# A four-batch convolution-attention block on one core: maxima in pairs, and a fold of output halves by DMA, GpSimd and transposes

## The chip, the core and the metric

The kernel runs on one core of one Trainium2 chip. TensorE (PE; its weight loads are PEld), VectorE (DVE), ScalarE (ACT) and GpSimd (POOL) run their own instruction streams and meet at semaphores; SyncE (SP) issues all the DMAs. The metric is the device time of one execution in microseconds (us); smaller is better.

## What is computed

The reference normalizes `x` (4 batches, 512 channels, 64 x 32 = 2048 positions) by groups, and runs one attention block on it, with a residual to `x`. Cut to what matters:

```python
xn = _layernorm(xp, gamma1, beta1)             # over the 512 channels, per position
q, k, v = jnp.split(xn @ w_qkv + b_qkv, 3, axis=-1)   # 8 heads of 64
scores = jnp.einsum('bhqd,bhkd->bhqk', q, k) * scale
attn = jax.nn.softmax(scores, axis=-1)
o = jnp.einsum('bhqk,bhkd->bhqd', attn, v)
o = _layernorm(o, gamma2, beta2) @ w_out + b_out + xn
return x + o
```

## The kernel before

Each factor of a product is split into a high part and a remainder, both in fp32r tiles, so a product is two or three matmuls. The four batches run one after the other; `x` is normalized at the start and, for the next batch, beside the last projection.

Within a batch there is a **slot** per head: 8 slots, 0 to 7. Slots come in pairs, an even head (`slot.odd` = 0) and an odd one, since the v projection serves two heads. A slot has 32 **units** (`u` = 0 to 31), 8 for each block `q` of 512 queries; a unit takes 256 keys. All engines walk the same units, each through a function `unit(slot, u)` of its own, in the order of its code:

- TensorE: 4 matmuls of scores (`scores`, L1051, L1052), then 4 of probabilities times v for the unit two before (`probs_times_v`, L1032, L1033; `LAG` = 2), then side work by a table, then 2 matmuls of scores for the maxima of a later block (`scores_for_max`, L1003). The side work: the next head's q and k projection in units 0 to 14 (`QK_PROJ`, 4 matmuls in three units of every four, L986), the next pair's v projection (`V_PROJ`, 6 matmuls a unit, units 24 to 27 of even and 16 to 19 of odd slots), and four transposes of v (`V_TURN`, L995, every other unit, 16 to 22 in even and 24 to 30 in odd slots). Slot 6 has no v projection, slot 7 no projection and no transposes, and maxima only up to unit 19. A unit without side work is called light below.
- ScalarE: two exponentials (L546) and the high part of the probabilities, `ph` (L550).
- GpSimd: the remainder `pl = probs - ph` (L437), one instruction a unit. The product of a unit needs its `pl`.
- VectorE: two additions to the running denominators (`sum_block`, L705, L709), and two maxima over 512 scores (`reduce_max`, L687), one after each addition.

The product with v comes out as 128 rows: 64 from v's high part, 64 from its remainder. After the last unit of a block they have to be added, turned to rows by query, and divided. That is the **fold** at `u` = 2, 10, 18, 26 (`FOLD`): ScalarE copies the product to `ot` (`take_output`, L524); TensorE multiplies each 128 columns of `ot` by a 128 x 64 matrix `fold` of two identities (L1015), which turns and adds at once, and the denominators by ones (L1016), all into bank 4, which is also the first bank of the maxima; VectorE takes the reciprocal and multiplies (`take_fold`, L718, L723). TensorE's next matmul for maxima waits for that (`o_ready`). In slot 7 the blocks go straight to `ob`, where the second layer norm reads them.

The maxima use two banks (4 and 5), one per matmul, with a semaphore each (`mx_free`). Before the first unit of a batch, 24 maxima are taken ahead (`PRO_MX`), with nothing else on TensorE but v's transposes.

SyncE issues from one hardware queue, in the order of its code: `store_heads` after each fold, `distribute` (6 DMAs of 128 KB, staged q and k), `max_row` (4 small DMAs, `NM_TURN`), the weights of a later head (`LOAD_QK`, `LOAD_V`, at unit 16), and in slot 7 the output weights (2 MB) and the seven other heads of `o` (`LOAD_OB` at unit 5, 3.5 MB).

Of the kernel before, what the change touches and what calls it, by code (L numbers as in the profile page):

```python
# [21 lines left out]
ALU = mybir.AluOpType  # L22
# [3 lines left out]
P = 128  # L26
BATCH, C, T = 4, 512, 2048
HEADS = 8
# [37 lines left out]
OUT_STATS = {20: (0, (0, 1)), 21: (1, (0, 1)), 28: (2, (0,)), 29: (2, (1,))}  # L66
# [6 lines left out]
OPEN = 4  # L73
# [16 lines left out]
PRO_TURN = {1 + 3 * t: t for t in range(NT)}  # L90
# [40 lines left out]
def program(nc, x, w_qkv, b_qkv, w_out, b_out, gamma1, beta1, gamma2, beta2, out):  # L131
# [11 lines left out]
    with ctx:  # L143
# [36 lines left out]
        ot = sb("ot", [P, W])  # L180
        rs = sb("rs", [P, 2, W])
        o_st = sb("o_st", [P, 2, 4, DH])
        nm4 = sb("nm4", [P, 2, 4, NT])
# [4 lines left out]
        fold = sb("fold", [P, DH])  # L188
# [28 lines left out]
        const_set, const_ready, fold_ready, par_in = sem("const_set"), sem("const_ready"), sem("fold_ready"), sem("par_in")  # L217
# [18 lines left out]
        mx_full, mx_free = sem("mx_full"), [sem("mx_free0"), sem("mx_free1")]  # L236
# [6 lines left out]
        fold_full = sem("fold_full")  # L243
# [16 lines left out]
        def _(sp):  # L260
# [90 lines left out]

            def beside(b, p, slot, u):
                s, b_h = slot.odd, p * 2 + slot.odd
                if not slot.has_next:
                    beside_last(b, slot, u)
                if u in FOLD and not (slot.first and u == LAG) and (slot.has_next or FOLD[u] < 0):
                    q = FOLD[u]
                    store_heads(b, b_h + (-1 if q < 0 else 0), slot.h + (-1 if q < 0 else 0), q % NT)
# [12 lines left out]
            def batch(b, final=False):  # L371
# [19 lines left out]
                for slot, u in turn(b, HEADS // 2 - 1, last_pair=True):  # L391
                    beside(b, HEADS // 2 - 1, slot, u)

# [25 lines left out]
        def _(pool):  # L419
# [12 lines left out]

            def unit(slot, u):

                pool.wait_ge(ph_ready, slot.units + (u + 1))
# [22 lines left out]
            def batch(b, final=False):  # L458
# [19 lines left out]
                for slot, u in turn(b, HEADS // 2 - 1, last_pair=True):  # L478
                    unit(slot, u)
                if not final:  # L480
# [10 lines left out]
        def _(act):  # L491
# [34 lines left out]
            def unit(slot, u, b=None):  # L526
                s = slot.odd

                if u in FOLD and not (slot.first and u == LAG):
                    take_output(slot, FOLD[u])  # L530
# [126 lines left out]
        def _(dve):  # L657
# [22 lines left out]
            def reduce_max(h, q, step, base, half, n):  # L680

                dve.wait_ge(mx_full, base + (n + 1))
# [3 lines left out]
                if step == 4 * NT - 1:  # L689
                    for parity in range(2):  # L690
                        dve.wait_ge(mx_free[parity], half + (n + 2 - parity) // 2)
# [19 lines left out]
            def take_fold(h, q, stores, direct=False, bank=BANK_FOLD):  # L711
# [5 lines left out]
                src = ps[:, bank, 0:4 * (DH + 1)].rearrange("p (t c) -> p t c", c=DH + 1)  # L717
                nc.vector.reciprocal(rden[:, :], src[:, :, DH]).then_inc(rden_ready, 1)  # L718
# [4 lines left out]
                nc.vector.tensor_tensor(dest, src[:, :, 0:DH],  # L723
# [91 lines left out]
            def unit(slot, u):  # L815
# [8 lines left out]
                folds = u in FOLD and not (slot.first and u == LAG)  # L824
                for i in range(2):
                    if i == 0 or not folds:
                        sum_block(slot, u, i)
                    if i == 0 and folds:
                        sum_block(slot, u, 1)
                        q = FOLD[u]  # L830
                        if q < 0:
                            take_fold(slot.h - 1, NT - 1, slot.stores - 16 * NT // 2)
                        else:
                            take_fold(slot.h, q, slot.stores, direct=not slot.has_next)
                    if steps:
                        ahead, q, step = steps[i]
# [441 lines left out]
```

## Time and profile before

| | us |
|---|---|
| runs (median) | 3842.66, 3846.55, 10012.75 (3846.55) |
| the profiled execution | 3845.16 |
| its span, first to last instruction | 3843.3 |
| PE busy, share of the span | 3613.7, 94% |
| DVE | 3241.8, 84% |
| POOL | 2663.9, 69% |
| ACT | 2595.0, 68% |

The span is the profiled execution's own; 1.9 us lie around it. The ends of matmuls are modelled, so how far TensorE is from its limit is read from the distance of one matmul's start to the next one's. Busy shares are means over stages; each stage has its own limit. Line numbers are those of the kernel before.

### The profile page before, as it was taken

How to read it: one execution, taken by the hardware profiler on the slowest of the kernel's cores; microseconds unless marked ns; L12 is line 12 of the kernel's file. 1: busy time of each engine (PE TensorE's matmuls, PEld its weight loads, DVE VectorE, ACT ScalarE, POOL GpSimd, SP SyncE). 2: the span in 40 equal slices, each digit the busy share in tenths (PEclk: the TensorE clock that was granted, in tenths of full speed). 3: DMA queues.
4: the chain of work that ended last, by engine and by line, in shares of the span. 5: the costliest groups of instructions: out<-in, count | busy, mean ns of one | idle time of the engine just before them, and what ended most of it. 6: DMA issues, size and time to landing. Idle time of an engine off the chain costs nothing. (4 is left out here: it accounts for less than half of the span.)

```text
span 3843.3 us, 62339 instructions
## 1 busy us (share of the span) xinstructions
PE 3613.7 (94%) x16432; PEld 2862.2 (74%) x16432; DVE 3241.8 (84%) x5438; ACT 2595.0 (68%) x3802; POOL 2663.9 (69%) x1104
## 2 busy tenths in 40 slices
PE   3999999998899999999889999999988999999988
PEld 1788888876578888887657888787765888888866
DVE  6888888888888888888978888888887888888885
ACT  2577777777367777777636777777753777777774
POOL 5577777776367777777556777777835777777772
PEclk8999999999899999999989999999998999999999
DMA  5222212212422221222242222221223222222122
GB/s 217 61 45 45 47 39 50 42 43 100 134 61 45 48 42 37 48 45 74 79 126 48 45 50 45 50 44 40 76 89 103 49 45 50 45 49 45 39 75 77
DMA packets 326332, 239.48 MB, mean 62 GB/s; under 512 B 225616, under 2 KB 250192, under 8 KB 322896
## 3 DMA queue, kind: packets, MB, share of 16 engines
q1 hardware_dynamic: 325968, 235.29, 24.0%
q8 instruction: 147, 2.41, 0.3%
q14 instruction: 217, 1.78, 0.2%
HBM read 86.02 MB, written 56.62 MB: 37 GB/s over the span
## 5 line engine op out<-in xcount | busy, mean ns | idle before, releaser
L437 POOL TENSOR_TENSOR pl<-probs,ph 128x1024 fp32r<-128x1024 f32 x1024 | 2448.2, 2402 | 837.7 <-ACT ph L550 829.5
L687 DVE TENSOR_REDUCE nm<-ps 128x1 f32<-128x512 f32 x2048 | 1386.5, 683 | 330.4 <-PE ps L1003 326.5
L546 ACT ACTIVATE probs<-ps 128x512 f32<-128x512 f32 x2048 | 1110.3, 594 | 399.3 <-PE ps L1052 375.7
L550 ACT ACTIVATE ph<-probs 128x1024 fp32r<-128x1024 f32 x1024 | 1086.0, 1061 | 298.5 <-PE ps L1033 290.5
L1032 PE MATMUL ps<-ph,v_hl 128*128 128x512 f32 x2048 | 821.7, 401 | 32.6 <-POOL pl L437 17.2
L1051 PE MATMUL ps<-q_hh,k_hl 128*128 128x512 f32 x2048 | 814.8, 398 | 19.7 <-ACT probs L546 19.4
L1052 PE MATMUL ps<-q_lm,k_h 128*128 128x512 f32 x2048 | 810.2, 396 | 0.0
L1033 PE MATMUL ps<-pl,v_hl 128*128 128x512 f32 x2048 | 805.9, 394 | 0.0
L1003 PE MATMUL ps<-k_hl,q_hh 128*128 128x512 f32 x2048 | 697.8, 415 | 39.4 <-DVE nm L687 14.9
L709 DVE TENSOR_TENSOR ps<-ps,probs 128x512 f32<-128x512 f32 x896 | 619.2, 691 | 8.3
L705 DVE TENSOR_TENSOR ps<-ps,probs 128x512 f32<-128x512 f32 x896 | 619.4, 691 | 7.3 <-ACT probs L546 5.1
L986 PE MATMUL ps<-xh,w_halves 128*128 128x512 f32 x1536 | 506.0, 399 | 27.4 <-DVE xl L877 27.4
L1003 PEld LDWEIGHTS ps<-k_hl,q_hh 128*128 128x128 f32 x2048 | 378.4, 190 | 204.8 <-DVE nm L687 96.6
L1032 PEld LDWEIGHTS ps<-ph,v_hl 128*128 128x128 f32 x2048 | 389.3, 190 | 166.9 <-POOL pl L437 55.6
L1051 PEld LDWEIGHTS ps<-q_hh,k_hl 128*128 128x128 f32 x2048 | 389.6, 190 | 95.5 <-ACT probs L546 26.6
L1052 PEld LDWEIGHTS ps<-q_lm,k_h 128*128 128x128 f32 x2048 | 390.1, 190 | 83.9
L1033 PEld LDWEIGHTS ps<-pl,v_hl 128*128 128x128 f32 x2048 | 389.0, 190 | 77.2
L986 PEld LDWEIGHTS ps<-xh,w_halves 128*128 128x128 f32 x1536 | 293.7, 193 | 94.4 <-issue 25.8
L986 PE MATMUL ps<-xl,w_halves 128*128 128x512 f32 x768 | 308.6, 402 | 0.0
L1015 PE MATMUL ps<-fold,ot 128*128 128x64 f32 x1024 | 201.2, 278 | 0.0
L1015 PEld LDWEIGHTS ps<-fold,ot 128*128 128x128 f32 x1024 | 164.7, 191 | 10.3
L1016 PE MATMUL ps<-ones,acc 128*128 128x1 f32 x1024 | 171.1, 236 | 0.0
(102 smaller groups left out, 2736.4 us busy)
## 6 DMA issues: line engine op xcount, KB each, us to landing
q_hh<-rs SPq DMA_DIRECT2D x224, 128.0 KB, 2.3
k_hl<-rs SPq DMA_DIRECT2D x224, 128.0 KB, 2.4
xb<-in_x_dram SPq DMA_DIRECT2D x16, 1024.0 KB, 8.0
w_halves<-w_scratch SPq DMA_DIRECT2D x128, 128.0 KB, 2.7
z_scratch<-xb SPq DMA_DIRECT2D x16, 1024.0 KB, 4.5
vt<-z_scratch SPq DMA_DIRECT2D x64, 256.0 KB, 3.0
out_dram<-vt SPq DMA_DIRECT2D x64, 256.0 KB, 3.2
k_h<-rs SPq DMA_DIRECT2D x112, 128.0 KB, 2.4
```

Of the source, the lines that this page charges most:

```text
L437: nc.gpsimd.tensor_tensor(pl[:, u % 2, :], probs[:, u % 2, :], ph[:, u % 2, :], ALU.subtract).then_inc(pl_ready, 1)
L546: e = nc.scalar.activation(probs[:, u % 2, i * W:(i + 1) * W], ps[:, BANK_S[(2 * u + i + 64 * s) % 3], :], ACT.Exp, scale=SCALE).then_inc( ...
L550: nc.scalar.activation(ph[:, u % 2, :], probs[:, u % 2, :], ACT.Copy).then_inc(ph_ready, 1)
L687: nc.vector.tensor_reduce(nm4[:, q % 2, i, kc:kc + 1], ps[:, BANK_MX[n % 2], :], op=ALU.max, axis=AX.X, negate=True).then_inc(mx_free[n % ...
L705: nc.vector.tensor_tensor(total, total, p, ALU.add).then_inc(acc_step, 1)
L709: nc.vector.tensor_tensor(into, total, p, ALU.add).then_inc(acc_ready, 1)
L986: last = nc.tensor.matmul(ps[:, bank, :], a[:, k, :], x[:, k, w], start=(i == 0), stop=(i == len(terms) - 1))
L1003: nc.tensor.matmul(ps[:, BANK_MX[n % 2], :], q_hh[s][:, qs:qs + P], k_hl[s][:, kc * W:(kc + 1) * W], start=True, stop=True).then_inc(mx_fu ...
L1032: nc.tensor.matmul(ps[:, BANK_PV, :], v, ph[:, u % 2, i * W:(i + 1) * W], start=(j == 0 and i == 0), stop=False)
L1033: last = nc.tensor.matmul(ps[:, BANK_PV, :], v, pl[:, u % 2, i * W:(i + 1) * W], start=False, stop=(j == UPB - 1 and i == 1))
L1051: nc.tensor.matmul(ps[:, bank, :], k_hl[s][:, k], q_hh[s][:, w], start=True, stop=False)
L1052: nc.tensor.matmul(ps[:, bank, :], k_h1[s][:, k], q_lm[s][:, w], start=False, stop=True).then_inc(s_ready, 1)
```

## The change

Five things change.

1. **Maxima in pairs.** TensorE issues both matmuls for maxima behind one wait, and VectorE takes the maximum over both banks, 1024 scores, in one instruction, after both additions. Ahead of the first unit of a batch the pairs alternate between banks 4, 5 and 6, 7.
2. **Halves aligned by a DMA and added by GpSimd.** `take_output` stays at units 2, 10, 18, 26 (`TAKE`). SyncE then copies the lower 64 rows of `ot` to `ot_low` (128 KB), and GpSimd adds them to the upper rows, ahead of the next unit's `pl`.
3. **The fold three units on**, at units 5, 13, 21, 29, by four 128 x 128 transposes whose outputs overlap: the right half of each is overwritten by the next.
4. **Loads moved.** `LOAD_QK` from unit 16 to 21, `LOAD_V` from 16 to 6, `LOAD_OB` from 5 to 8.
5. **At the batch's end** the last fold stands behind the second block of the output projection instead of the first.

```diff
-LOAD_QK, LOAD_V = 16, 16
+LOAD_QK, LOAD_V = 21, 6
-FOLD = {UPB * n + LAG: n - 1 for n in range(NT)}
+TAKE = {UPB * n + LAG: n - 1 for n in range(NT)}
+FOLD = {UPB * n + LAG + 3: n - 1 for n in range(NT)}
-LOAD_OB, LOAD_Z = 5, 14
+LOAD_OB, LOAD_Z = 8, 14
-OPEN = 4
+OPEN = 6
+BANK_PRO = [4, 6]
...
+            def bring_low(slot, q):
+
+                sp.wait_ge(ot_ready, slot.h * NT + (q + 1))
+                sp.dma_start(ot_low[:, :], ot[DH:P, :]).then_inc(low_in, 16)
+
             def beside(b, p, slot, u):
                 s, b_h = slot.odd, p * 2 + slot.odd
+                if u in TAKE and not (slot.first and TAKE[u] < 0):
+                    bring_low(slot, TAKE[u])
...
+            def add_halves(slot, q):
+
+                pool.wait_ge(low_in, slot.h * (16 * NT) + 16 * (q + 1))
+                nc.gpsimd.tensor_tensor(ot[0:DH, :], ot[0:DH, :], ot_low[:, :], ALU.add).then_inc(both_ready, 1)
+
             def unit(slot, u):
 
+                if u - 1 in TAKE and not (slot.first and TAKE[u - 1] < 0):
+                    add_halves(slot, TAKE[u - 1])
                 pool.wait_ge(ph_ready, slot.units + (u + 1))
...
-                nc.vector.tensor_reduce(nm4[:, q % 2, i, kc:kc + 1], ps[:, BANK_MX[n % 2], :], op=ALU.max, axis=AX.X,
-                                        negate=True).then_inc(mx_free[n % 2], 1)
+                scores = ps[:, first_bank:first_bank + 2, :].rearrange("p a w -> p (a w)")
+                nc.vector.tensor_reduce(nm4[:, q % 2, i, kc // 2:kc // 2 + 1], scores, op=ALU.max, axis=AX.X,
+                                        negate=True).then_inc(mx_free, 1)
...
+                sum_block(slot, u, 0)
+                if folds:
...
+                        take_fold(slot.h, q, slot.stores, direct=not slot.has_next)
+                sum_block(slot, u, 1)
+                if steps:
+                    ahead, q, step = steps[0]
+                    reduce_max(slot.h + ahead, q, step, slot.mx, slot.mx_half, u)
...
-                pe.wait_ge(ot_ready, slot.h * NT + (q + 1))
+                pe.wait_ge(both_ready, slot.h * NT + (q + 1))
                 pe.wait_ge(acc_ready, slot.units + (q + 1) * UPB)
                 for i in range(4):
-                    o, w = i * (DH + 1), slice(i * P, (i + 1) * P)
-                    nc.tensor.matmul(ps[:, bank, o:o + DH], ot[:, w], fold[:, :], start=True, stop=True)
-                    last = nc.tensor.matmul(ps[:, bank, o + DH:o + DH + 1], acc[:, q % 2, w], ones[:, :],
+                    w = slice(i * P, (i + 1) * P)
+                    nc.tensor.transpose(ps[:, bank, i * DH:i * DH + P], ot[:, w], ident[:, :])
+                    last = nc.tensor.matmul(ps[:, bank, 5 * DH + i:5 * DH + i + 1], acc[:, q % 2, w], ones[:, :],
                                             start=True, stop=True)
...
-                        if (t, c) == (0, 0):
+                        if (t, c) == (0, 1):
                             fold_output(after, -1, bank=BANK_ACC)
```

How instructions move, at three places. First TensorE in an even slot: before, the fold of unit 18, with v's transposes (L995) between it and the matmuls for maxima (L1003). The rows run from the unit's last product with v.

```order
L1033 MATMUL ps<-pl,v_hl 128x512
L1060 REGISTER_ALU
L1015 MATMUL ps<-fold,ot 128x64 [waits acc_ready,ot_ready,mx_free0]
L1016 MATMUL ps<-ones,acc 128x1
...
L995 MATMUL ps<-ident,vt 128x128 [waits vt_ready,v_lo]
L995 MATMUL ps<-ident,vt 128x128 x3
L1003 MATMUL ps<-k_hl0,q_hh0 128x512 [waits mx_free0,o_ready]
L1003 MATMUL ps<-k_hl0,q_hh0 128x512 [waits mx_free1]
```

The same fold of the changed kernel stands in unit 21, which has no transposes (L1030 is the transpose of the fold, L1018 a matmul for maxima).

```order
L1048 MATMUL ps<-pl,v_hl 128x512
L1075 REGISTER_ALU
L1030 MATMUL ps<-ident,ot 128x128 [waits acc_ready,both_ready,mx_free]
L1031 MATMUL ps<-ones,acc 128x1
...
L1018 MATMUL ps<-k_hl1,q_hh1 128x512 [waits mx_free,o_ready]
L1018 MATMUL ps<-k_hl1,q_hh1 128x512
L1063 REGISTER_ALU
L1066 MATMUL ps<-q_hh0,k_hl0 128x512 [waits e_ready]
```

The matmul for maxima, which waits for VectorE's `o_ready`, now follows the fold's last matmul directly. Second, GpSimd of the changed kernel around a block's end; before, the `pl` instructions follow each other.

```order
L454 TENSOR_TENSOR pl<-probs,ph 128x1024 [waits pv_done,ph_ready]
L445 ISA
L446 TENSOR_TENSOR ot<-ot,ot_low 64x512 [waits low_in]
L452 REGISTER_ALU
L454 TENSOR_TENSOR pl<-probs,ph 128x1024 [waits pv_done,ph_ready]
```

The addition stands ahead of the next unit's `pl`, and holds it back if the DMA's `low_in` is late. Third, SyncE in slot 7 of the changed kernel: the store of the head before, the loads of slot 7, and the copy of the lower half for block 0.

```order
L314 DMA o_scratch<-o_st 128x4x64
L319 REGISTER_ALU
L320 DMA v_hl<-wo_scratch 128x2048 [waits pv_done]
L321 DMA w_halves<-wo_scratch 128x2048
L323 ISA
L325 DMA ob<-o_scratch 128x4x448 [waits o_out1,o_out0]
L325 DMA ob<-o_scratch 128x4x448 x3
L357 DMA ot_low<-ot 64x512 [waits ot_ready]
L310 DMA q_lm<-nm 1x128x1 [waits nm_ready]
```

Before, nothing of block 0 of slot 7 passed through the queue behind these loads but the small rows of maxima (L310 here).

## Rows read from the trace of the kernel before

**Rows 1.** The page: busy time and share of the span, by engine.
```profile
PE 3613.7 (94%) x16432; PEld 2862.2 (74%) x16432; DVE 3241.8 (84%) x5438; ACT 2595.0 (68%) x3802; POOL 2663.9 (69%) x1104
```

**Rows 2.** Windows: length, busy PE, PEld, DVE, ACT, POOL (instructions), granted clock, DMA share, GB/s.
```profile
1502.73:1505.90 3.17, 3.17 (x15) 2.63 (x14) 2.49 (x5) 2.15 (x3) 2.54 (x2) 1.00 0.10 1
...
1771.80:1775.20 3.40, 3.40 (x9) 2.65 (x8) 1.95 (x3) 1.19 (x2) 0.52 (x1) 0.50 0.22 43
```

**Rows 3.** Timeline, a fold ahead of projection matmuls: start, length, engine, line, instruction.
```profile
1293.39 0.30 PEld L1015 LDWEIGHTS ps<-fold,ot 128*128 128x128 f32 x2
...
1293.84 0.30 PEld L1015 LDWEIGHTS ps<-fold,ot 128*128 128x128 f32 x2
...
1294.76 0.48 PE L986 MATMUL ps<-xl,w_halves 128*128 128x512 f32 x1
...
1295.76 0.70 PE L1003 MATMUL ps<-k_hl,q_hh 128*128 128x512 f32 x2
```

**Rows 4.** Timeline, unit 18 of an even slot: a fold ahead of transposes.
```profile
1341.25 0.40 PE L1051 MATMUL ps<-q_hh,k_hl 128*128 128x512 f32 x1
...
1342.52 0.50 PE L1032 MATMUL ps<-ph,v_hl 128*128 128x512 f32 x1 [0.17 <-ACT ot L524]
...
1344.94 2.37 POOL L437 TENSOR_TENSOR pl<-probs,ph 128x1024 fp32r<-128x1024 f32 x1 [0.48 <-ACT ph L550]
...
1345.25 0.63 PE L995 MATMUL ps<-ident,vt 128*128 128x128 f32 x4
...
1346.12 0.73 PE L1003 MATMUL ps<-k_hl,q_hh 128*128 128x512 f32 x2 [0.24 <-DVE o_st L723]
```

**Rows 5.** Timeline of PE, unit 26 of slot 6: a fold with nothing behind it.
```profile
1770.07 0.33 PE L1016 MATMUL ps<-ones,acc 128*128 128x1 f32 x2
1771.23 0.79 PE L1003 MATMUL ps<-k_hl,q_hh 128*128 128x512 f32 x2 [0.82 <-DVE o_st L723]
1771.82 0.63 PE L1051 MATMUL ps<-q_hh,k_hl 128*128 128x512 f32 x1
...
1775.67 0.39 PE L1051 MATMUL ps<-q_hh,k_hl 128*128 128x512 f32 x1
```

**Rows 6.** Groups by line: instruction, count, busy us, mean ns, idle us before and releaser.
```profile
L437 POOL TENSOR_TENSOR pl<-probs,ph 128x1024 fp32r<-128x1024 f32 x1024 | 2448.2, 2402 | 837.7 <-ACT ph L550 829.5 <-PE ps L1033 1.3
...
L1015 PE MATMUL ps<-fold,ot 128*128 128x64 f32 x1024 | 201.2, 278 | 0.0
...
L995 PE MATMUL ps<-ident,vt 128*128 128x128 f32 x512 | 77.6, 274 | 0.0
...
L849 DVE TENSOR_TENSOR gb<-gb,ps 128x2048 f32<-128x2048 f32 x16 | 36.5, 2283 | 21.4 <-PE ps L1151 21.4
...
L445 POOL TENSOR_TENSOR sq<-sq 128x512 f32<-128x512 f32 x8 | 12.2, 1526 | 0.6
L445 POOL TENSOR_TENSOR probs<-probs 128x512 f32<-128x512 f32 x8 | 10.6, 1322 | 0.6
```

**Rows 7.** Timeline of DVE in a light unit: four instructions lie between the two starts.
```profile
1382.45 0.69 DVE L705 TENSOR_TENSOR ps<-ps,probs 128x512 f32<-128x512 f32 x1
...
1384.84 0.69 DVE L705 TENSOR_TENSOR ps<-ps,probs 128x512 f32<-128x512 f32 x1
```

**Rows 8.** Waits in total: who waited for whom, us, times, longest.
```profile
PE ps L1003 <- DVE nm L687: 14.9, 51, 0.5
```

**Rows 9.** DMA issues: KB of each and median us from issue to landing.
```profile
q_hh<-rs SPq DMA_DIRECT2D x224, 128.0 KB, 2.3
...
ob<-o_scratch SPq DMA_DIRECT2D x16, 896.0 KB, 12.0
```

**Rows 10.** Timeline, first and last of the maxima ahead of a batch's units.
```profile
1069.08 2.64 DVE L687 TENSOR_REDUCE nm<-ps 128x1 f32<-128x512 f32 x4 [2.73 <-PE ps L1003]
...
1084.61 1.41 DVE L687 TENSOR_REDUCE nm<-ps 128x1 f32<-128x512 f32 x2 [0.17 <-PE ps L1003]
```

**Rows 11.** Timeline, PE's third block of the output projection at a batch's end.
```profile
1903.66 0.50 PE L1130 MATMUL ps<-xh,v_hl 128*128 128x512 f32 x1 [1.17 <-DVE vt L766]
```

More of the change, by code:

```diff
@@ L89 @@
 PRO_MX = 24
-PRO_TURN = {1 + 3 * t: t for t in range(NT)}
+BANK_PRO = [4, 6]
+PRO_TURN = {1: 0, 2: 1, 4: 2, 5: 3}
 SLOT_MX = 4 * KB
@@ L350, in _ @@
             sp.wait_ge(w_out, 64 * NK)
+            def bring_low(slot, q):
+                sp.wait_ge(ot_ready, slot.h * NT + (q + 1))
+                sp.dma_start(ot_low[:, :], ot[DH:P, :]).then_inc(low_in, 16)
             def beside(b, p, slot, u):
                 s, b_h = slot.odd, p * 2 + slot.odd
+                if u in TAKE and not (slot.first and TAKE[u] < 0):
+                    bring_low(slot, TAKE[u])
                 if not slot.has_next:
                     beside_last(b, slot, u)
-                if u in FOLD and not (slot.first and u == LAG) and (slot.has_next or FOLD[u] < 0):
+                if u in FOLD and not (slot.first and FOLD[u] < 0) and (slot.has_next or FOLD[u] < 0):
                     q = FOLD[u]
@@ L479, in batch @@
                     unit(slot, u)
+                add_halves(Slot(b + 1, 0, 0), -1)
                 if not final:
@@ L527, in unit @@
                 s = slot.odd
-                if u in FOLD and not (slot.first and u == LAG):
-                    take_output(slot, FOLD[u])
+                if u in TAKE and not (slot.first and TAKE[u] < 0):
+                    take_output(slot, TAKE[u])
                 if not slot.has_next and u - 1 in OUT_TURN:
@@ L823, in unit @@
                 steps = max_steps(slot, u)
[L824 to L836, printed above, removed]
-                        reduce_max(slot.h + ahead, q, step, slot.mx, slot.mx_half, 2 * u + i)
+                folds = u in FOLD and not (slot.first and FOLD[u] < 0)
+                sum_block(slot, u, 0)
+                if folds:
+                    q = FOLD[u]
+                    if q < 0:
+                        take_fold(slot.h - 1, NT - 1, slot.stores - 16 * NT // 2)
+                    else:
+                        take_fold(slot.h, q, slot.stores, direct=not slot.has_next)
[3 more added lines that the diff above has]
+                    reduce_max(slot.h + ahead, q, step, slot.mx, slot.mx_half, u)
             dve.wait_ge(par_in, 80)
             dve.wait_ge(const_ready, 1)
-            nc.vector.tensor_tensor(fold[:, :], ident[:, 0:DH], ident[:, DH:P], ALU.add).then_inc(fold_ready, 1)
             nc.vector.tensor_tensor(bias_y[:, :], par[:, 1, :], par[:, 4, :], ALU.add).then_inc(bias_ready, 1)
@@ L1090, in unit @@
                     turn_v(slot.h + 1, slot.pair + slot.odd, t)
-                for i, (ahead, q, step) in enumerate(max_steps(slot, u)):
-                    if i == 0 and folds(slot, u):
+                if max_steps(slot, u):
+                    ahead, q, step = max_steps(slot, u)[0]
+                    if folds(slot, u):
                         pe.wait_ge(o_ready, slot.h * NT + (FOLD[u] + 1))
@@ L1095, in unit @@
                         pe.wait_ge(spread_in, (slot.staged + 1) * (96 * NT))
-                    scores_for_max(slot.h + ahead, s ^ ahead, q, step, slot.mx_half, 2 * u + i)
+                    scores_for_max(slot.h + ahead, s ^ ahead, q, step, slot.mx_half + u)
             def folds(slot, u):
-                return u in FOLD and not (slot.first and u == LAG)
+                return u in FOLD and not (slot.first and FOLD[u] < 0)
             def steps_before(slot, u):
@@ L1204, in batch @@
                 pe.wait_ge(qk_lo, b * (HEADS * NT) + NT)
[L1205 to L1209 removed]
+                for j in range(PRO_MX // 2):
+                    if j == 1:
+                        pe.wait_ge(vt_ready, b * (HEADS // 2 * NT) + NT)
+                    if j in PRO_TURN:
+                        turn_v(b * HEADS, b * (HEADS // 2), PRO_TURN[j], bank=PRO_TURN[j])
+                    q, step = divmod(2 * j, 16)
+                    scores_for_max(b * HEADS, 0, q, step, b * (BATCH_MX // 2) + max(j - 1, 0), BANK_PRO[j % 2])
                 pe.wait_ge(rows_set, (b + 1) * 4)
```

62 lines of the change are left out of this document (29 added, 33 removed).

## The prediction

> **What bounds the kernel now.** I read the page first. TensorE is busy 94% of the span and VectorE 84% [rows 1], so the first question is whether TensorE is at its limit or waits inside that share. The windows answer it for a unit with projection: 14 matmuls in 3.17 us, 0.226 us each, at a granted clock of 1.00 [rows 2], with no wait. Such units end when TensorE ends. A light unit has 10 matmuls, 2.27 us by that rate, but two other engines need longer: VectorE issues its four instructions in 2.39 us, one behind the other (1382.45 to 1384.84) [rows 7], and GpSimd's `pl` takes 2.40 [rows 6]. So light units are held by VectorE and GpSimd alike, at about 2.4. Then I read the folds in the timeline, by what stands behind them: projection matmuls [rows 3], transposes [rows 4], nothing [rows 5]. A faster fold is worth its full length on TensorE wherever nothing else ends later. Lighter VectorE work is worth little in a light unit, since GpSimd stays at 2.40.
>
> The sum is made per batch, in us, against the profiled execution's 3845.16 (its span is 3843.3), which is 1.4 below the median 3846.55. A batch has 32 folds: 31 within slots, one at its end.
>
> **Term 1, a shorter fold: 14.4 gained.** Four of the fold's weight loads take 0.45 (1293.39 to 1293.84) [rows 3], so a load and its matmul take 0.11. A product with `fold` is recorded as two such pairs, a transpose as one: the 512 products of the program are 1024 matmuls in L1015, the 512 transposes of v are 512 in L995 [rows 6]. So the fold goes from 16 pairs to 12, from 1.80 to 1.35, and 32 of them save 14.4. That a transpose of `ot` costs what one of v does is assumed: same type, same 128 x 128.
>
> **Term 2, the wait for VectorE's share of the fold: 8.0 lost.** Behind the fold TensorE may not write bank 4 until VectorE has multiplied. With four projection matmuls between, the wait is 1295.76 - 1294.76 = 1.00, less 4 x 0.226: 0.09 [rows 3]. With four transposes it is 1346.12 - 1345.25 = 0.87, less 0.45: 0.42 [rows 4]. With nothing it is 1771.23 - 1770.07 = 1.16, less 0.2 for the two matmuls in the first row: 0.95 [rows 5]. Before, a batch has 19 folds of the first kind, 7 of the second, 4 of the third: 8.4. Now units 5 and 13 keep their projection (13 folds), but 21 and 29 have neither projection nor transposes in any slot: 14 folds there and two of slot 7 are of the third kind. 13 x 0.09 + 16 x 0.95 = 16.4. VectorE itself is not late: it now needs only one addition ahead of the fold.
>
> **Term 3, GpSimd's addition: 8.0 lost.** The trace has no 64 x 512 addition. Half of `pl` (half its elements in a row) would be 1.20, the two 128 x 512 additions of L445 took 1.32 and 1.53 [rows 6]. I take 1.32, an addition of the same length on tiles in use. In the projection units GpSimd has 3.17 - 2.40 free per unit, so the additions at units 3 and 11 are hidden (if not, 1.3 each, 13 a batch). Not so in the light stretch of an even slot. Unit 18 begins at 1341.25, its product with v waits for `ot` until 1342.52, 0.36 longer than four matmuls of scores need, and `pl` of unit 18 starts at 1344.94, 3.7 after the unit [rows 4]. Without its fold unit 18 is 2.27 + 0.45 + 0.36 = 3.08, units 19 and 20 are 2.27 and 2.72, and the product with `pl` of unit 19 is due 0.91 into unit 21, at 8.98. GpSimd delivers it at 3.7 + 2.40 + 1.32 + 2.40 = 9.8. So TensorE waits 0.8 (0.7 to 1.0 over the bounds). That holds for unit 21 of four even slots, 29 of three odd ones, and three folds of slot 7: ten. The v projection covers the others.
>
> The Trainium skill ("GPSIMD Engine Reference", Elementwise — side-by-side cycle accounting) states about 2.6 cycles per element for a two-input `tensor_tensor`. At the 1.2 GHz of that page's specifications I estimate 1.1 us for 512 elements, which is under both rows of L445; the term would be 6 by it.
>
> **Term 4, maxima in pairs: 3.0 gained.** From 512 to 2048 elements out of PSUM an instruction goes from 0.69 to 2.28 [rows 7, 6], 1.04 ns per element. A pair is then 1.22 long, and 1.13 from start to start if it overlaps as the rows of 512 do (0.69 long, 0.60 apart). Its bounds are 1.07 (no fixed part) and 1.20 (nothing saved). A light unit on VectorE falls from 2.39 to 2.33, under GpSimd's 2.40, so nothing comes of that by itself. What can go is TensorE's wait for a free bank, 14.9 in all, 3.7 a batch [rows 8]; I take 3.0. The pair also gives up a bank in between: TensorE needs the whole pair of the unit before. In a light unit that pair is done about 0.66 + 1.22 = 1.9 after its first matmul, and TensorE comes back after 2.27, so this adds no wait where VectorE is in time.
>
> **Term 5, the clock: 1.5 gained.** Behind the fold of rows 5 the granted clock is 0.50 [rows 2], the lower level of 1.2 GHz, and the unit takes 1775.67 - 1771.82 = 3.85 instead of 2.39 [rows 5]: 1.5 lost. TensorE had done a fold of small matmuls and then waited 0.95. Behind folds followed by projection or transposes the matmuls keep their 0.23. At most of the four open places of a batch the clock falls, I count three. Now sixteen places are open, with a fold a quarter shorter ahead of the same wait. Bounds are none and sixteen; I take two, since the thin stretch is nearer to that of rows 4, where the clock held.
>
> **Term 6, SyncE's queue in slot 7: 2.2 lost.** The loads of slot 7 now stand behind the store that follows the fold of unit 5, and ahead of the copy for unit 10. That fold ends some 17 into the slot (units of 2.4, the fold's unit 5.4), the last of the loads is issued at about 23 and, at 12.0 from issue to landing [rows 9], lands at 35. The copy is issued at 28.8. Alone it would land 2.3 later [rows 9], ahead of GpSimd, which is free at 33; behind the loads it lands at 35.3. GpSimd waits 2.2, and with it `pl` of unit 11 and TensorE's unit 13. Bounds: 0, if the copy passes the loads, and 7, if the loads start 5 later.
>
> The Trainium skill ("DMA: Bandwidth & Descriptors", Queues, rings and completion order) states that each DMA engine consumes the descriptors of a ring in order. By it the copy cannot start ahead of the loads on an engine they share, and the term stands; 12.0 for a load against 2.3 for a small copy [rows 9] agree with that. Without it the term is zero.
>
> The other loads moved cost nothing: `LOAD_V` at 6 falls between two `distribute`, whose copies take 2.3 [rows 9] of the 12 until the next; `LOAD_QK` at 21 has 11 units until its use. If that cover failed, the next slot's first projection would wait some 3. In other slots the copy's 2.3 lies beside `pl`.
>
> **Term 7, ahead of the units: 1.7 gained.** The 24 maxima take 16.9, from 1069.08 to 1084.61 + 1.41 [rows 10], where 24 x 0.60 is 14.4. Twelve pairs are 13.6, and half of their waits should go with four banks. Bounds 0 and 3.3.
>
> **Term 8, the batch's end: 2.7 lost.** The last fold now stands 12 matmuls (2.7) later. VectorE meets it in its order ahead of the first residual, which the third block of the projection already waits for, by 1.17 [rows 11]. Bounds 0 and 4.
>
> Sum: 14.4 - 8.0 - 8.0 + 3.0 + 1.5 - 2.2 + 1.7 - 2.7 = -0.3 a batch, about 1 us slower over four: **3846**.
>
> **Rivals.** *Slower: the clock falls behind the open folds.* Each fall a batch costs 4 x 1.5 = 6. With eight it is 3882, with all sixteen 3930; since the other terms cancel, every fall beyond two makes the kernel slower than before. For it: rows 5. Against it: the fold is shorter, and rows 4 held with a like fold. *Faster: TensorE keeps the fold's saving.* If the additions, the copies and the batch's end are hidden, terms 3, 6 and 8 fall away, 12.9 a batch: 3794. For it: GpSimd is idle 31% of the span; against it: not in the light stretches. *The queue:* term 6 at 7 gives 3865. *The change does not do what it says:* a pair that takes twice one maximum leaves terms 4 and 7 at nothing: 3865.
>
> **Chances.** The forecast, 3825 to 3865, 0.45; the clock 0.2; the hidden additions 0.17; the queue 0.1; the pair 0.08. The range reaches from the hidden additions' 3794 to the half of the clock's case, 3800 to 3900, and leaves out about 0.2. Two per cent is about what a measurement of this kernel can tell from no change: under 3769 only the hidden additions together with shorter waits would come, 0.05; over 3923 only nearly all of the clock's falls, 0.08; within, 0.87.
>
> **What would show it.** A fold of 1.35 and light folds followed by 0.95 of idle TensorE; an addition near 1.3; a pair at 1.13; in slot 7 a GpSimd that waits for `low_in`; granted clock 1.00 behind most folds of units 21 and 29. Clock rows of 0.50 there, an addition of 2 us, or `pl` on time in unit 21 would make this wrong.

## The result and the profile after

The changed kernel takes **3871.29 us** (3869.59 to 3872.72), the kernel before 3846.55: ratio **1.0067**, 95% interval 1.0055 to 1.0079. It is 0.67% slower, 24.7 us or 6.2 a batch, where the forecast was 3846 and -0.3 a batch. The time lies in the range, but the kernel is not level with the one before. Two terms that the forecast had as small losses are the main part of why, and a third that it had as a gain was a loss.

Page, mean clock and waits of the changed kernel (the last five rows: who waited for whom, us in total, times, longest):

```profile
PE 3560.3 (92%) x15920; PEld 2801.6 (72%) x15920; DVE 3248.5 (84%) x4413; ACT 2585.8 (67%) x3802; POOL 2819.1 (73%) x1232
core 0: 3869.0 us, clock 0.966
DVE rden L733 <- PE ps L1031: 119.1, 120, 4.7
PE ps L1047 <- POOL pl L454: 56.6, 57, 4.6
PE ps L1018 <- DVE o_st L738: 46.2, 60, 0.8
POOL ot L446 <- DMA ot_low<-ot: 32.4, 8, 5.2
PEld ps L1030 <- DVE nm L703: 32.9, 76, 0.8
```

TensorE is busy for 53 us less than in [rows 1] and done later: what it saved, it waits. Its mean granted clock is 0.966, before it was 0.973. As a share of the span that is 131.5 us of full speed not granted against 103.8, 28 us more, about the size of the loss. The mean alone proves nothing: in the profiled execution of e3 below it is 0.967 and the time is 3842. So the reader asks two things: where does TensorE wait now, and behind which waits is the clock low.

The lines that the change put in (groups by line: count, busy us, mean ns, idle us before):

```profile
L703 DVE TENSOR_REDUCE nm<-ps 128x1 f32<-128x1024 f32 x1024 | 1247.7, 1220 | 237.4 <-PE ps L1018 234.9
L446 POOL TENSOR_TENSOR ot<-ot,ot_low 64x512 f32<-64x512 f32 x128 | 168.1, 1313 | 32.4 <-DMA ot_low<-ot 32.4
L1030 PE MATMUL ps<-ident,ot 128*128 128x128 f32 x512 | 151.5, 311 | 2.4 <-DVE nm L703 0.3
```

A pair is 1.22 long (forecast 1.22), the addition 1.31 (forecast 1.32). These two sizes were right. By the Trainium skill ("GPSIMD Engine Reference", Elementwise — side-by-side cycle accounting) the estimate for the addition was 1.1. The measurement decides.

**Where the 24.7 went**, by stretches (a unit runs from its first scores matmul to the next unit's). Slots 0 to 6 of a batch take 698.8 before and 698.4 after. Slot 7 takes 99.0 and 100.8. From a batch's last unit to the next batch's first it is 146.0 and 152.7. So the main part is level, and four batches' ends and slots 7 make the loss. These are sums of one profiled execution of each kernel; stretches that a run leaves as they are differ by up to 2 a batch (slots 0 to 6 take 696.3 in e12 below).

**Slots 0 to 6.** A fold ahead of projection (its first row in the kernel before, then unit 5 of slot 2), then one with nothing behind it (unit 21 of slot 1), with the clock of that unit and of the next two:

```profile
1293.06 0.33 PE L1015 MATMUL ps<-fold,ot 128*128 128x64 f32 x2
```
```profile
1305.96 0.33 PE L1030 MATMUL ps<-ident,ot 128*128 128x128 f32 x1
...
1306.99 0.28 PE L1031 MATMUL ps<-ones,acc 128*128 128x1 f32 x2
1307.13 0.48 PE L999 MATMUL ps<-xh,w_halves 128*128 128x512 f32 x1
```
```profile
1258.94 0.28 PE L1031 MATMUL ps<-ones,acc 128*128 128x1 f32 x2
1259.96 0.73 PE L1018 MATMUL ps<-k_hl,q_hh 128*128 128x512 f32 x2 [0.73 <-DVE o_st L738]
```
```profile
core 0: us, PE busy (x), PEclk, DMA share, GB/s
1255.95:1260.56 4.61, 3.88 (x24) 1.00 0.07 2
1260.56:1265.20 4.64, 4.64 (x22) 1.00 0.46 99
```

Against [rows 3] and [rows 5]: from its first row to the first projection matmul the fold takes 1.17 (1305.96 to 1307.13) where it took 1.70 (1293.06 to 1294.76), so 0.53 is saved where 0.45 was forecast. But it starts later: on the mean of 124 folds 0.34 after the start of the last product with v, before 0.23, as its weight load now waits until VectorE has read the whole pair of maxima (the row of L1030 in the waits above). The mean covered unit takes 4.63 instead of 5.04 (unit 5 against 2) and 4.66 instead of 4.98 (13 against 10), 0.36 saved. The open fold idles 0.73 behind itself (0.82 in the forecast's way of reckoning), and the clock stays at 1.00. Of the 56 open folds of slots 0 to 6, four have the clock at 0.50 behind them. Before, the clock fell behind 11 of the 16 open folds, three in slot 6 as in [rows 5] and eight in slot 7; in the same slot 6 it now holds behind the fold of unit 29:

```profile
1778.13:1780.59 2.46, 1.45 (x7) 1.00 0.12 1
```

**Slot 7, batch 1.** SyncE's issues (`x4` are the four loads of `ob`), GpSimd, TensorE in unit 13, and the clock before, during and after its wait:

```profile
1806.93 0.43 SPq L320 DMA_DIRECT2D v_hl<-wo_scratch  x1
1807.41 0.44 SPq L321 DMA_DIRECT2D w_halves<-wo_scratch  x1
1808.55 4.89 SPq L325 DMA_DIRECT2D ob<-o_scratch  x4
1817.85 0.50 SPq L357 DMA_DIRECT2D ot_low<-ot  x1
```
```profile
1825.30 1.26 POOL L446 TENSOR_TENSOR ot<-ot,ot_low 64x512 f32<-64x512 f32 x1 [2.59 <-DMA ot_low<-ot]
```
```profile
1828.90 0.79 PE L1047 MATMUL ps<-ph,v_hl 128*128 128x512 f32 x1 [3.58 <-POOL pl L454]
1829.50 0.63 PE L1048 MATMUL ps<-pl,v_hl 128*128 128x512 f32 x1
```
```profile
1816.50:1824.20 7.70, 7.32 (x31) 1.00 1.02 371
1824.20:1828.90 4.70, 1.12 (x5) 0.92 0.22 46
1828.90:1838.70 9.80, 9.06 (x28) 0.51 0.26 89
```

The copy lands 7.4 after its issue instead of the usual 2.2 and GpSimd waits 2.59 for it (2.6 to 3.6 in the four batches; the four longer waits of L446 stand at the batches' ends, where GpSimd has nothing else to do): the forecast's 2.2, almost to the place. TensorE then waits 3.58, and here the forecast stopped. Behind that wait the clock is 0.50 for some ten us, the matmuls follow each other at 0.43 instead of 0.23, and units 13 and 14 take 10.5 and 4.0 (here and below, the mean of the four batches).

**The batch's end, batch 1**, the counterpart of [rows 11]: TensorE and VectorE (L733 is the fold's reciprocal, L781 the residual, L1146 a block of the output projection), and the clock:

```profile
1897.14 0.80 PE L1047 MATMUL ps<-ph,v_hl 128*128 128x512 f32 x1 [2.18 <-POOL pl L454]
...
1914.36 0.79 PE L1146 MATMUL ps<-xh,v_hl 128*128 128x512 f32 x1 [4.65 <-DVE vt L781]
```
```profile
1909.25 0.18 DVE L733 RECIPROCAL rden<-ps 128x4 f32<-128x4 f32 x1 [4.67 <-PE ps L1031]
...
1909.93 2.47 DVE L748 BATCH_NORM_STATS2 bn<-ob 128x6 f32<-128x512 f32 x4
...
1913.56 0.74 DVE L781 SCALAR_TENSOR_TENSOR vt<-ps,bias_y,vt 128x512 f32<-128x512 f32 x1
```
```profile
1896.50:1903.20 6.70, 6.06 (x14) 0.50 0.28 71
1914.30:1920.00 5.70, 5.64 (x14) 0.50 0.39 138
```

VectorE stands 4.67 before the fold, which it must take in order, then makes the statistics of the last rows, and only then the residual that the third block waits for. That block waits 4.65 where it waited 1.17, and starts 25.4 after the last unit's start where it started 19.1. It then runs at 0.50, in all four batches. So did the last products and the first block, behind a wait of 2.18; that this is not the loss is seen in e1.

### The profile page after: what moved, and what is told of

Same layout as the page of the kernel before. It is cut to its first block, busy times and chain, and to the rows that moved or that the text cites. A ratio compares the mean times of both kernels' runs of the same rounds, so it can differ in the third digit from the quotient of the medians.

```text
span 3869.0 us, 59829 instructions
## 1 busy us (share of the span) xinstructions
PE 3560.3 (92%) x15920; PEld 2801.6 (72%) x15920; DVE 3248.5 (84%) x4413; ACT 2585.8 (67%) x3802; POOL 2819.1 (73%) x1232
## 4 chain that ended last, share of the span: by engine, by line
PE 65%; DVE 11%; issue 11%; POOL 9%; ACT 2%; DMA 1%; SPq 0%; DVEq 0%; POOLq 0%; ACTq 0%
PE ps L999 13%; PE ps L1047 9%; PE ps L1048 9%; PE ps L1018 9%; PE ps L1066 8%; PE ps L1067 8%; POOL pl L454 8%; DVE nm L703 2%; PE ps L1030 2%; PE ps L1031 2%; DVE ps L720 2%; PE ps L1167 1%; PE ps L1146 1%; PE ps L1148 1%; PE ps L1147 1%
## 5 line engine op out<-in xcount | busy, mean ns | idle before, releaser
L703 DVE TENSOR_REDUCE nm<-ps 128x1 f32<-128x1024 f32 x1024 | 1247.7, 1220 | 237.4 <-PE ps L1018 234.9
L1018 PE MATMUL ps<-k_hl,q_hh 128*128 128x512 f32 x2048 | 671.7, 410 | 61.9 <-DVE o_st L738 46.2
L720 DVE TENSOR_TENSOR ps<-ps,probs 128x512 f32<-128x512 f32 x896 | 620.5, 693 | 25.8 <-ACT probs L564 22.0
L1018 PEld LDWEIGHTS ps<-k_hl,q_hh 128*128 128x128 f32 x2048 | 367.2, 191 | 166.5 <-DVE o_st L738 56.2
L999 PEld LDWEIGHTS ps<-xh,w_halves 128*128 128x128 f32 x1536 | 294.9, 192 | 94.5 <-issue 25.8
L446 POOL TENSOR_TENSOR ot<-ot,ot_low 64x512 f32<-64x512 f32 x128 | 168.1, 1313 | 32.4 <-DMA ot_low<-ot 32.4
L999 PEld LDWEIGHTS ps<-xl,w_halves 128*128 128x128 f32 x768 | 147.6, 192 | 29.4
L460 POOL TENSOR_TENSOR probs<-probs 128x1024 f32<-128x1024 f32 x8 | 18.9, 2359 | 201.6 <-ACT probs L598 201.6
```

What stands on the lines that cost most here:

```text
L703: nc.vector.tensor_reduce(nm4[:, q % 2, i, kc // 2:kc // 2 + 1], scores, op=ALU.max, axis=AX.X, negate=True).then_inc(mx_free, 1)
L720: nc.vector.tensor_tensor(total, total, p, ALU.add).then_inc(acc_step, 1)
L999: last = nc.tensor.matmul(ps[:, bank, :], a[:, k, :], x[:, k, w], start=(i == 0), stop=(i == len(terms) - 1))
L1018: nc.tensor.matmul(ps[:, first_bank + half, :], q_hh[s][:, qs:qs + P], k_hl[s][:, kc * W:(kc + 1) * W], start=True, stop=True).then_inc(mx ...
```

## Experiments

Losses below are by ratio to the kernel before, times 3846: the changed kernel stands at +25.8. In the code, `...` marks lines left out.

**e1: the last fold back behind the first block.**

```
-                        if (t, c) == (0, 1):
+                        if (t, c) == (0, 0):
```


> The changed kernel with one part undone: the batch's last fold stands behind the first block of the output projection again, instead of behind the second. Theory (late fold): VectorE meets the fold in its order ahead of the first residual, so a fold that stands 12 matmuls later holds the residual, the third block and, through the wait, TensorE's clock. Then the stretch from a batch's last unit to the next batch's first, 152.6 us in the changed kernel and 146.9 before, goes back by 4 to 7, the wait for rden behind the fold falls from 4.67 to under 2, and the time falls by 4 x 4 to 4 x 7: 3843 to 3855. Rival (late addition): the copy and the addition of the last 64 rows are themselves the late part, the fold's products then wait at the earlier place for GpSimd, and the time stays within 2 us of 3871.

3847.49 us, ratio 1.0007 (0.9997 to 1.0017): 23 of 25.8 come back, 5.8 a batch. From last unit to first unit it takes 145.7. VectorE waits 0.66 for the fold, the third block 1.45:

```profile
1897.76 0.18 DVE L733 RECIPROCAL rden<-ps 128x4 f32<-128x4 f32 x1 [0.66 <-PE ps L1031]
1902.88 0.50 PE L1146 MATMUL ps<-xh,v_hl 128*128 128x512 f32 x1 [1.45 <-DVE vt L781]
```
```profile
1889.67:1895.70 6.03, 6.03 (x14) 0.50 0.31 80
1902.88:1908.00 5.12, 5.04 (x23) 1.00 0.62 227
```

The late fold is the cause, not the addition. The clock windows (first block, third block) say which low clock went with it: behind the third block's wait the clock is now 1.00 in all four batches. Behind the wait ahead of the first block it still falls in three of the four, and the stretch is as short as before, so that fall is not the loss.

**e2: the output weights' loads at unit 3 of slot 7**, `ob` left at 8.

```
-LOAD_OB, LOAD_Z = 8, 14
+LOAD_WO, LOAD_OB, LOAD_Z = 3, 8, 14
...
-                if u == LOAD_OB:
+                if u == LOAD_WO:
...
+                if u == LOAD_OB:
```


> The changed kernel with the loads of the output weights at unit 3 of slot 7 instead of unit 8; the loads of ob stay at unit 8. Theory (the queue): in slot 7 the copy for unit 10 lands late because these loads stand ahead of it on SyncE's queue, unit 13 takes 10.5 us instead of some 5.7 and the clock is 0.50 behind it. Then unit 13 falls to about 5, slot 7 from 100.8 to 95 or 96, and the time by 4 x 4 to 4 x 6: 3847 to 3855. Rival (ob): the loads of ob alone hold the copy as long; then unit 13 keeps over 9 us and the time stays within 3 us of 3871.

3843.62 us, ratio 1.0001 (0.9991 to 1.0011): 25 back, 6.3 a batch. The copy lands 4.1 after its issue behind the loads of `ob` alone, GpSimd no longer waits, unit 13 takes 5.66 and unit 14 2.30, slot 7 93.9. No run moved the loads of `ob` back to unit 5.

**e3: the addition over 8 columns.**

```
-                nc.gpsimd.tensor_tensor(ot[0:DH, :], ot[0:DH, :], ot_low[:, :], ALU.add)...
+                nc.gpsimd.tensor_tensor(ot[0:DH, 0:8], ot[0:DH, 0:8], ot_low[:, 0:8], ALU.add)...
```


> The changed kernel with GpSimd's addition of the two halves over 8 columns instead of 512, so most of the addition is left out and its result is not the whole sum. Theory (GpSimd in the light stretch costs what the forecast says): about ten places a batch wait 0.8 for pl; they go, 8 a batch, and at the batch's end 1.3 more: 3834 to 3842. Rival (hidden addition): GpSimd's addition lies beside the wait for the copy and other work, and its removal gives under 2 a batch: 3863 to 3871.

3844.08 us, ratio 1.0006 (0.9996 to 1.0015): 23 back, 5.9 a batch, between the two theories' ends and nearer to the first. The short addition still takes 0.20, so 1.1 of its 1.31 is gone. In the thin stretches unit 21 of an even slot goes from 5.09 to 4.74 and unit 29 of an odd one from 5.19 to 4.80: 0.4 a place, half of the 0.8 of term 3. In slot 7 units 5 and 21 go from 5.75 to 4.86 and from 4.69 to 3.61, so there the 0.8 was near. In the profiled execution slots 0 to 6 are 3.2 a batch shorter; slot 7 is 2.4 shorter and the batch's end 2.7, where, as far as the trace shows, the shorter addition shortens the waits ahead of a low clock.

**e4: the pairs alone, in the kernel before.** The fold's products, loads and additions stay; maxima are taken as in the change.

> The kernel before with one part of the change alone: maxima taken in pairs, in the units and ahead of them; folds, loads and additions as before. Theory: 3.0 a batch from the wait for a free bank and 1.7 to 1.9 ahead of the units, 4.7 in all, so 3846 - 19 = 3827, at least 3830 to 3840. Rival (light units stay with GpSimd): only the part ahead of the units is gained, 1.9 a batch: 3839. Rival (a bank less in between costs TensorE): 3850 or more.

3849.04 us, ratio 1.0013 (1.0004 to 1.0023): slower by 5, so no theory of a gain holds, and the rival of the bank given up is the nearest. Ahead of the first batch's units it gains 2.8, but the middle slots go from 100.4 to 100.8, and slots 0 to 7 together lose 2.7 a batch. In a light unit of slot 3 VectorE's two sums now stand side by side, and TensorE's weight load for the next pair waits until the whole pair is read:

```profile
1454.34 0.69 DVE L703 TENSOR_TENSOR ps<-ps,probs 128x512 f32<-128x512 f32 x1
...
1455.07 0.70 DVE L707 TENSOR_TENSOR ps<-ps,probs 128x512 f32<-128x512 f32 x1
...
1455.68 1.21 DVE L686 TENSOR_REDUCE nm<-ps 128x1 f32<-128x1024 f32 x1
```
```profile
1454.48 0.30 PEld L1002 LDWEIGHTS ps<-k_hl,q_hh 128*128 128x128 f32 x2 [0.42 <-DVE nm L686]
```

The second sum starts 0.73 after the first, whose result it reads, where 0.60 lay between two instructions in [rows 7]; a light unit takes 2.48 instead of 2.39 or the forecast's 2.33. The pair itself starts 0.61 behind the second sum, so the longer unit is VectorE's. That made two suspects, the order of the sums and the bank.

**e11: that order alone, in the kernel before** (sum, sum, maximum, maximum; single maxima, two banks).

```
                 for i in range(2):
-                    if i == 0 or not folds:
-                        sum_block(slot, u, i)
+                    if i == 0:
+                        sum_block(slot, u, 0)
+                        sum_block(slot, u, 1)
```


> The kernel before with VectorE's order changed and nothing else: the two sums of a unit side by side, then the two maxima, instead of sum, maximum, sum, maximum. Theory (the second sum reads what the first writes, and starts 0.73 after it instead of 0.60; in the old order the maximum between them hid that): a light unit takes 2.39 + 0.13 = 2.52 on VectorE, 1.4 times what pairs alone lost within the units, some 0.6 a slot: 3860 to 3870. Rival (the pairs' loss was the bank that TensorE gives up in between): this order keeps the banks and the time stays at 3843 to 3850.

3847.06 us, ratio 1.0004 (0.9994 to 1.0014). The theory was right on the unit and wrong on the time: VectorE's light unit is 2.53 (1454.15 to 1456.68), yet the middle slots stay at 100.4 to 100.6. What the light units lose, the first units of the thin stretch give back (unit 21 of an odd slot takes 2.28 instead of 2.72): VectorE enters it with a lead. So the order alone is no loss; whether it is one together with the pairs, where a light unit is nearly as long (2.48) and unit 21 takes 2.54, is not shown.

```profile
1454.15 0.69 DVE L705 TENSOR_TENSOR ps<-ps,probs 128x512 f32<-128x512 f32 x1
1454.88 0.70 DVE L709 TENSOR_TENSOR ps<-ps,probs 128x512 f32<-128x512 f32 x1
...
1456.68 0.69 DVE L705 TENSOR_TENSOR ps<-ps,probs 128x512 f32<-128x512 f32 x1
```

**e8: e1 and e2 together.**

> The changed kernel with both parts undone at once: the last fold behind the first block of the output projection, and the loads of the output weights at unit 3 of slot 7. One at a time they gave 24 and 28 of 3871. Theory (two separate losses, one in slot 7 and one at the batch's end): they add, 3871 - 24 - 28 = 3819, at least 3815 to 3824, clearly under the kernel before. Rival (one loss that only moves: what slot 7 gains the batch's end gives back): 3838 to 3844.

3819.15 us, ratio 0.9927 (0.9911 to 0.9944): the two losses are separate and add, to 54 below the changed kernel.

**e9: the copy on ScalarE's queue.**

```
-                sp.wait_ge(ot_ready, slot.h * NT + (q + 1))
-                sp.dma_start(ot_low[:, :], ot[DH:P, :]).then_inc(low_in, 16)
...
                 nc.scalar.activation(ot[:, :], ps[:, BANK_PV, :], ACT.Copy).then_inc(ot_ready, 1)
+                act.wait_ge(ot_ready, slot.h * NT + (q + 1))
+                nc.scalar.dma_start(ot_low[:, :], ot[DH:P, :]).then_inc(low_in, 16)
```


> The changed kernel with the copy of ot's lower half issued by ScalarE on its own queue, right behind the instruction that writes ot, instead of by SyncE. Theory (order in the queue): the copy of slot 7's unit 10 waits because 5.5 MB of loads stand ahead of it in one queue; on another queue it lands in 2 to 3, unit 13 falls from 10.5 to 5 to 6, as with the loads moved, and the time by 20 to 28: 3843 to 3851. Rival (the DMA engines are shared by all queues and full of the loads): the copy lands as late, 6 or more behind its issue, unit 13 keeps 9 or more, and the time stays at 3865 to 3875.

3870.07 us, ratio 1.0058 (1.0041 to 1.0075): neither theory whole. In slot 7 of batch 1 the copy lands 6.1 after its issue instead of 7.4, now ahead of the last load but still late:

```profile
1824.25 0.47 ACTq L536 DMA_DIRECT2D ot_low<-ot  x1
1830.43 1.28 POOL L438 TENSOR_TENSOR ot<-ot,ot_low 64x512 f32<-64x512 f32 x1 [0.82 <-DMA ot_low<-ot]
```

The loads fill the DMA engines (share 1.02 in the changed kernel's window above), whichever queue the copy stands in. The Trainium skill ("DMA: Bandwidth & Descriptors", Issuing engines are not separate DMA queues) says that all issuers' transfers run interleaved on the same 16 engines. The trace agrees: 6.1 on a queue of its own. Unit 13 still falls to 6.9, as GpSimd's wait is 0.82 instead of 2.59 and the clock holds behind it in three of the four batches; but ScalarE's wait for its own `ot` makes the units of the copies up to 0.7 longer, and that eats the gain.

**e10: matmuls into the wait.** Only time on TensorE is added, nothing comes earlier.

```
                 scores(slot, u)
+                if u == 13 and not slot.has_next:
+                    for _ in range(12):
+                        nc.tensor.matmul(ps[:, BANK_PROJ, :], k_hl[s][:, 0:P], q_hh[s][:, 0:W], start=True, stop=True)
```


> The changed kernel with 12 extra matmuls of 512 columns into a bank that nobody reads, on TensorE in unit 13 of slot 7 ahead of its product with v, where it waited 3.58 us for pl. They leave the late copy and GpSimd's wait as they are. Theory (most of the loss there is the clock, which falls to 0.50 behind the wait): the wait is filled, the granted clock stays 1.00 behind it, unit 13 takes 7 to 8 instead of 10.5 and the next unit 2.3 instead of 4.0: 3 to 5 a batch, 3851 to 3859. Rival (the loss is the wait itself, for a copy that lands 7.4 after its issue): unit 13 stays at 10 or more, 3869 to 3873.

3853.59 us, ratio 1.0019 (1.001 to 1.0029): 18.5 back, 4.6 a batch, by doing more. TensorE waits 1.39 instead of 3.58, and the rest of unit 13 and what follows has the full clock:

```profile
1823.66 0.50 PE L1047 MATMUL ps<-ph,v_hl 128*128 128x512 f32 x1 [1.39 <-POOL pl L454]
```
```profile
1823.40:1829.50 6.10, 5.11 (x28) 1.00 0.40 134
1829.50:1836.00 6.50, 6.47 (x28) 1.00 0.01 1
```

Units 13 and 14 take 9.1 and 2.6 on the mean: 2.8 of the 4.6 are there. In three batches the clock holds; in the fourth TensorE still waits 1.77, the clock falls, and the two units take 10.6 and 3.7. The rest lies in stretches that e10 leaves as they are, and is not placed. So of slot 7's loss a good part is the clock behind the wait and not the wait.

**e12: the first residual ahead of the fold on VectorE**, the fold left late.

```
+                residual(b, 0, 0)
                 take_fold(b * HEADS + (HEADS - 1), NT - 1, 0, direct=True, bank=BANK_ACC)
...
-                    residual(b, 0, c)
+                    if c:
+                        residual(b, 0, c)
```


> The changed kernel with the last fold left behind the second block of the output projection, but VectorE taking the first residual ahead of the fold instead of behind the fold and the statistics of the last rows. Theory (the loss at the batch's end is VectorE's order: fold, statistics, then the residual that the third block waits for): the third block no longer waits 4.65, the clock holds, and 3 to 6 a batch come back: 3847 to 3859. Rival (the fold or the addition itself is too late for what follows): the wait moves to the next block and the time stays at 3868 to 3874.

3858.06 us, ratio 1.0034 (1.002 to 1.0048): 13 back, 3.2 a batch, half. The third block runs at once, but the fourth meets the same wait, for the second residual, and again a low clock behind it:

```profile
1910.80 0.80 PE L1148 MATMUL ps<-xh,v_hl 128*128 128x512 f32 x1 [4.09 <-DVE vt L781]
```

So both halves of what was expected came: time is won as in the theory, and the wait moves on to the next block as in the rival. That VectorE's order is the chain from the late fold to TensorE is shown by this; the cure is the earlier fold.

**e6: the other loads back at unit 16** (`LOAD_QK, LOAD_V = 16, 16`).

> The changed kernel with the loads of the projection weights back at unit 16 in every slot, ahead of the copy for unit 18. As the forecast costed the move, at nothing: 0.9 MB a slot is done before the copy is issued, some 5 us later, so the time stays at 3868 to 3874. Rival (these loads hold the copy too, as those of slot 7 do): every slot waits 1 to 5 at unit 21, and the time is 3900 or more.

3869.11 us, ratio 1.0054 (1.0034 to 1.0074): no difference that these runs can tell. The move was free, as costed.

**e5: every fold one unit earlier** (`UPB * n + LAG + 2`), **and e7: e1, e2 and e5 together.**

> The changed kernel with every fold one unit earlier, at units 4, 12, 20 and 28. Behind units 20 of an even slot and 28 of an odd one transposes of v stand again, so a batch has seven open folds fewer. Theory (the wait for VectorE's share of the fold is paid as costed): 7 x 0.5 = 3.5 a batch, and 3855 to 3860. Rival (GpSimd's addition is not done a unit earlier): TensorE waits for it at the fold, some 1 at every fold in the thin stretches, and the time is 3871 or more.

3852.99 us, ratio 1.0015 (1.0006 to 1.0025): 20 back, 5 a batch. Units 20 and 21 of an even slot take 4.81 and 2.29 instead of 2.76 and 5.09. Covered units lose some (5.05 for unit 4, against 4.63 for unit 5).

> The three edits together: last fold behind the first block, output weights at unit 3, folds one unit earlier. If all three add as the theories have it: 3819 - 14 = 3805. If the earlier folds wait for GpSimd: 3819 or more; if they bring the copy of slot 7 back behind other loads: over 3825.

**3808.19 us**, ratio 0.9898 (0.9882 to 0.9915): faster than both kernels, by 1.0% and 1.7%.

**e13: e7 without the pairs**, all maxima one by one as in the kernel before.

> The kernel of the three edits (late fold, output weights and fold's unit mended; 3808, ratio 0.9898) with the maxima one by one again, in two banks handed back one by one, in the units and ahead of them, as in the kernel before. Theory (pairs only help ahead of the units, 2.0 a batch, and cost nothing or little within the units once the folds are shorter): the time rises by 4 to 8, to 3812 to 3816. Rival 1 (within the units pairs lose what they lost alone, some 3.2 a batch more than they gain ahead): the time falls to 3801 to 3805. Rival 2 (pairs gain the 3.0 of term 4 within the units too): the time rises by 20, to 3828.

3803.08 us, ratio 0.9895 (0.9879 to 0.9912), against 0.9898: the time lies on rival 1, the two intervals overlap. The stretches say more. From the last unit to the next batch's first, e7 takes 146.8 and e13 148.6: the pairs gain 1.8 there. Within the units e7 takes 788.8 a batch and e13 785.9: they lose 3.0. Most of it is at the fold: its bank is one of the pair's, and it waits until the whole pair is read. Waits and the first row of the fold in unit 4 of slot 2, e7, then that row in e13:

```profile
PE ps L1031 <- DVE nm L704: 20.6, 56, 0.4
1286.68 0.33 PE L1031 MATMUL ps<-ident,ot 128*128 128x128 f32 x1 [0.36 <-DVE nm L704]
```
```profile
1287.43 0.27 PE L1033 MATMUL ps<-ident,ot 128*128 128x128 f32 x1
```

In e13 the fold's products have no such wait; units 4 and 12 take 4.84 and 4.83 there, 5.05 and 5.00 in e7, thirteen such folds a batch. e13 also puts back the order of the sums, so the two are not told apart here.

## Why the prediction was wrong

- **Term 8, the batch's end: mis-sized.** Forecast 2.7 ("the last fold now stands 12 matmuls (2.7) later"), measured 5.8 (e1). The mechanism was named: VectorE meets the fold in its order ahead of the residual. But only the shift of the fold was priced. The wait grew by 3.5, the statistics stand between fold and residual, and the clock behind the longer wait was in no term.
- **Term 6, SyncE's queue: mis-sized.** Forecast 2.2, measured 6.3 (e2). GpSimd's wait itself came as worked out, 2.59 against 2.2: the last load landed 36.5 into the slot where 35 was expected. What was left out: TensorE's wait, with term 3's addition in it, is 3.58, and the clock falls behind it (e10). Of the 6.5 that units 13 and 14 lost, 2.8 is the clock alone (e10). Nor is order in the queue the whole reason why the copy is late: on another queue it still needs 6.1 (e9).
- **Term 4, maxima in pairs: wrong in sign.** "3.0 gained" came out as 2.7 lost within the units when the pairs stand alone (e4), and 3.0 in the mended kernel (e7 against e13). The pair is as fast as forecast; the statement that giving up a bank adds no wait failed at the fold, which shares that bank. In the changed kernel the pairs were not taken out, but its fold starts 0.11 later for them, an estimated 3.5 over 32 folds, while the waits for a free bank fell only from 14.9 to 12.6 in all. Why the light stretches of e4 lose 0.4 a slot is not settled: e11 shows the order of the sums to be no loss alone, and with pairs no run has that order and the wait of 0.42 for the bank apart.
- **Term 3, the addition: too large, and by other places.** Forecast 8.0, measured 5.9 (e3): 0.4 instead of 0.8 in the thin stretches of slots 0 to 6, the rest in slot 7 and where the clock falls.
- **Term 1, the fold: too small.** It takes 1.17 where it took 1.70, not 1.35 where it took 1.80: 0.53 a fold, 17.0 over 32 instead of 14.4. The wait for the pair, counted under term 4 here, takes part of it back, so the units show 0.36.
- **Terms 2 and 7: near.** Waits for the fold's output are 46.2 us at 60 places and 2.9 at four more, 12.3 a batch, where sixteen open folds were costed at 15.2; by the same profile they were 5.0 before, so 7.3 was lost where 8.0 was forecast. Ahead of the units 1.8 is gained (e13) where 1.7 was forecast, though the forecast read the row before the last as the last: the 24 maxima end with a row at 1086.19, 0.69 long, and take 17.8, not 16.9. The covered folds and the loads moved in other slots (e6) cost what was said.
- **Term 5 and the clock's rival looked in the wrong place.** Both asked whether the clock falls behind open folds. With unit 13 of slot 7 left aside, where the copy is late, it fell behind 4 of them, 1 a batch where it was 2.75 before, so the term's 1.5 gained was rather 2.6 (an estimate, at its 1.5 a fall). It fell instead behind waits that the same prediction had priced in terms 6 and 8, of 3.58 and 4.65.

With these sizes the forecast's sum, in the order of its terms and with 0.6 gained less 3.5 lost for the pairs, becomes 17.0 - 7.3 - 5.9 - 2.9 + 2.6 - 6.3 + 1.8 - 5.8 = -6.8 a batch, where -6.2 was measured. This is an estimate, and so close in part by luck: terms 3, 6 and 8 share waits, and the separate removals add up to more than the loss (23, 25 and 23 of 25.8). That the shorter fold and the other terms gain beside the losses, e8 shows: 54 for two removals.

## What to carry to other kernels

A new wait of TensorE can cost its length and then the clock behind it, as 3.58 and 4.65 did here: read in the trace which waits of that length had a low granted clock behind them, and add that to the term. A step that is moved should be followed through each in-order engine to the last one that waits; here the fold held the statistics, these held the residual, and that held TensorE. Two instructions made into one also hand back their buffers as one, so look who else uses the buffer.

## What the hardware showed that was not expected

- The same wait has not always the same clock behind it. At a batch's end TensorE waited 2.18 for `pl` in the changed kernel and went on at a clock of 0.50, in all four batches. Before the change it waited longer at that place and kept 1.00 in three batches (the row below is one of them); in the fourth, behind 2.40, the clock fell. What tells the two apart is not shown.

```profile
1892.91 0.50 PE L1032 MATMUL ps<-ph,v_hl 128*128 128x512 f32 x1 [2.38 <-POOL pl L437]
```

- Twelve matmuls whose result nobody reads made a kernel 18 us faster (e10), where TensorE kept its clock in three batches of four.
- A VectorE addition that waits for the result of the one ahead starts 0.73 after it (1454.34 to 1455.07 in e4), an instruction that does not 0.61 (1455.07 to 1455.68), at lengths of 0.69 and 0.70.
